# Two recurrences in narrow bf16 products: sixteen zero columns ahead of the parts of h, and the last gate's products moved to the end of a step

## The chip, the cores and the metric

The kernel runs on one core of a Trainium2 chip. The metric is the device time of one execution in microseconds (us). Three runs of the kernel before gave a median of 3034.11 us (3032.83 to 3043.35).

## What is computed

The reference is a model of two layers on x of shape (4, 512, 256), in fp32:

```python
x = x + attn0(cond0(x, c))        # gated state-space mixer, chunked
x = x + ffn0(cond2_0(x, c))       # recurrence A, then a mixture of 1 shared + 7 routed experts
x = x + attn1(cond1(x, c))        # recurrence B, then a time-mixing layer
x = x + ffn1(cond2_1(x))          # modulated weights, then a tree of 8 x 255 gated nodes
```

The change concerns the two recurrences, each of 512 steps for 4 sequences and 256 channels.

Recurrence A (`_L0_cond2_ref`), with fused = sigmoid([x_t, h] w_W + w_b) split into two gates, hidden and output:

```python
memory = x_t @ wx_W + wx_b + hidden * (h @ wh_W + wh_b)
h = output * h + (1 - output) * tanh(memory)
```

Recurrence B (`_L1_cond_ref`), with gates f, o, g = x_t Wk + h Wr:

```python
c = c * sigmoid(f) + (1 - sigmoid(f)) * tanh(g)
h = sigmoid(o) * tanh(c)
```

Step t+1 needs h of step t. B reads the output of the experts, which read the output of A.

## The kernel before

**Stages.** The mixer of the first layer runs over the four sequences (to about 320 us). Then come 17 slots of 32 steps (`slot`): slot i does the steps of A for its 32 time steps and, between them one by one, the steps of B for the 32 time steps of slot i-1, and after them the experts, router and input projections for the 128 tokens (32 steps x 4 sequences) that A has just produced. So slot 0 has A alone, slot 16 has B alone, and 15 slots have both (480 pairs of a step of A and a step of B). The last stage (from about 2700 us) is the second layer's time mixing and its tree.

**A step on PE (`step`, products on L683).** The channels lie on 128 partitions in two halves (KD = 2). The state h in fp32 is split into SPL = 3 bf16 parts: h rounded, the rest, the rest of the rest. The weights are split in the same way (`wA3`, `wB3`). Part 2 of the weights meets part 0 of h alone, part 1 meets parts 0 and 1, part 0 meets all three. With 4 sequences, a product thus streams 4, 8 or 12 columns past a 128x128 load of weights. There are 6 tiles of 128 gate channels (MG = 6), 2 halves of the contraction and 3 parts, so 36 products a step. The tiles lie in groups, each with a PSUM bank of its own: A has (tiles 0-3) and (4-5), B has (0-1), (2-3) and (4-5). PE waits for each part of h (A_h, A_rest, A_lo, or B_h, B_rest, B_lo), and signals (A_pre, B_pre) when a group is complete. The order was: part 2 of all groups; part 1 and 0 of the first group, signal; then part 1 and 0 of each further group, signal.

**Inputs of the steps.** A PSUM bank holds QUAD = 4 steps: per tile and step one column block for each part of h and one for the input term, which DVE copies in ahead (`a_bring` L1287, `b_bring` L1332), every four steps.

**DVE and ACT.** DVE sums the column blocks of a group with a tensor_reduce (`total`, L1251; `a_sum` writes XsA, `b_sum` writes smB), ACT takes sigmoids and tanhs (A: L963, L965, L966, L968; B: L972, L973, L975, L977, L979), DVE does the scans and products (L1292 for cA, hfA and cB; `a_keep` L1309, `b_keep` L1343, `b_out` L1353) and splits the new h (`a_rest` L1319, `a_low` L1323, `b_rest` L1357, `b_low` L1361). Every engine works in the order written. On DVE, one pair is:

```python
b_out(m-1); a_sum(n,s,0); b_rest(m); a_sum(n,s,1); b_low(m); a_cand(n); a_keep(n)
b_sum(m,s,0); a_out(n); b_sum(m,s,1); a_rest(n+1); b_keep(m); b_sum(m,s,2); a_low(n+1); b_cell(m)
```

POOL copies each new h away (L410, L415).

**Experts.** Router (L706), gate and up products (L742), down products (L754), spreading of routing weights (L715) and input projections (L653) are fp32 products of up to 128 columns, on PE back to back.

Of the kernel before, what the change touches and what calls it, by code (L numbers as in the profile page):

```python
# [16 lines left out]
BF16 = mybir.dt.bfloat16  # L17
U32 = mybir.dt.uint32
ALU = mybir.AluOpType
ACT = mybir.ActivationFunctionType  # L20
AX = mybir.AxisListType

P = 128
B, T, D = 4, 512, 256
KD = D // P
# [13 lines left out]
CT_ = SL * B  # L39
NSLOT = T // SL  # L40
SPL = 3
MG = 3 * KD
COLS_A, COLS_B = (4, 5, 0, 1, 2, 3), (0, 1, 4, 5, 2, 3)

# [7 lines left out]
QUAD = 4  # L52
# [12 lines left out]
def build(nc, d, out):  # L65
    ctx = ExitStack()
    with ctx:
        def sb(name, shape, dt=F32):
            return ctx.enter_context(nc.sbuf_tensor(name, shape, dt))
# [4 lines left out]
        def wait(eng, s, v):  # L74

            if isinstance(v, int) and v <= 0:
                return
            eng.wait_ge(s, v)

        ps = ctx.enter_context(nc.psum_tensor("ps", [P, 8, 512], F32))  # L80
# [16 lines left out]
        wA3 = sb("wA3", [P, SPL, KD, 3 * D], BF16)  # L97
        wBx = sb("wBx", [P, KD, 3 * D])
        wB3 = sb("wB3", [P, SPL, KD, 3 * D], BF16)
        bA = sb("bA", [P, MG + KD])  # L100
# [6 lines left out]
        XsB = sb("XsB", [P, MG, CT_])  # L107
# [22 lines left out]

        hfA, hfB = (sb(n, [P, SPL * KD * B * z]) for n, z in (("hfA", 2), ("hfB", 1)))
        hA3 = hfA[:].rearrange("p (a k b z) -> p a k b z", a=SPL, k=KD, b=B)
        hB3 = hfB[:].rearrange("p (a k b) -> p a k b", a=SPL, k=KD)
        topA = hfA[:].bitcast(BF16).rearrange("p (a k b z) -> p a k b z", a=SPL, k=KD, b=B)[:, :, :, :, 3]
        topB = hfB[:].bitcast(BF16).rearrange("p (a k b z) -> p a k b z", a=SPL, k=KD, b=B)[:, :, :, :, 1]
        sA = sb("sA", [P, 2 * KD, B, 2])
        smB = sb("smB", [P, MG, B])
        sB = sb("sB", [P, 2 * KD, B])  # L140
# [53 lines left out]
        def rest(e):  # L194
# [24 lines left out]
        fin, kS, vS, kp, pd, ev, mm, k1, q, er, tS, tB, num = (  # L219
            v[n].rearrange("p (k t) -> p k t", k=KD)  # L220
            for n in ("fin", "kS", "vS", "kp", "pd", "ev", "mm", "k1", "q", "er", "tS", "tB", "num"))
# [144 lines left out]
        def _(pool):  # L366
# [7 lines left out]
            nc.gpsimd.memset(uB[:], 0.0).then_inc(c_set, 1)  # L374
            nc.gpsimd.memset(uA[:], 0.0).then_inc(c_set, 1)
            nc.gpsimd.memset(xr[:, :, TOK:], 0.0).then_inc(c_set, 1)
            nc.gpsimd.memset(gates1[:, KD * B:], 1.0).then_inc(c_set, 1)
            pool.wait_ge(c_set, 11)

            nc.gpsimd.affine_select(out=ident[:], in_=ident[:], compare_op=ALU.not_equal, fill=1.0, base=0,  # L380
                                    pattern=[[-1, P]], channel_multiplier=1).then_inc(c_set, 1)
# [97 lines left out]
            done = 2  # L479
# [20 lines left out]
        def _(pe):  # L500
# [15 lines left out]


            pe.wait_ge(d_p0, 16 * 5)
            pe.wait_ge(c_set, 15)
            bdt = ps[:, 7, 0:UN * 72].rearrange("p (c n) -> p c n", c=UN)  # L520

            def x_proj(g, u_ready):
# [9 lines left out]
            for it in range(1, B + 1):  # L532
# [101 lines left out]
                for m in range(KD):  # L634
                    for k in range(KI):
# [1 line left out]
                last.then_inc(p_out, 1)  # L637


            YA, YB = ([(lo, hi, ps[:, j, 0:(hi - lo) * QUAD * (SPL + 1) * B].rearrange("p (m q a b) -> p m q a b", q=QUAD,  # L640
                                                                                        a=SPL + 1, b=B))
                       for j, lo, hi in banks] for banks in (((0, 0, 4), (3, 4, MG)), ((1, 0, 2), (5, 2, 4), (6, 4, MG))))
            XG = ps[:, 5].rearrange("p (m t) -> p m t", t=CT_)
            XCA = ps[:, 6, 0:KD * CT_].rearrange("p (m t) -> p m t", t=CT_)
# [26 lines left out]
            def step(i, s, w3, cols, h3, Y, x_in, ready, done):  # L671

                n, q = SL * i + s + 1, s % QUAD
                if q == 0:
                    wait(pe, x_in, len(Y) * (QS * i + s // QUAD + 1))

                def products(part, groups):

                    parts = SPL - part
                    for lo, hi, y in groups:  # L680
                        for m in range(lo, hi):
                            for k in range(KD):
                                last = mm_(y[:, m - lo, q, 0:parts], w3[:, part, k, cols[m] * P:(cols[m] + 1) * P],  # L683
                                           h3[:, 0:parts, k], start=part == 2 and m == lo and k == 0,
                                           stop=part == 0 and k == KD - 1, skip_group_check=True)
                    return last

                wait(pe, ready[0], n)
                products(2, Y)
                wait(pe, ready[1], n)  # L690
                products(1, Y[0:1])
                wait(pe, ready[2], n)
                products(0, Y[0:1]).then_inc(done, 1)
                for group in Y[1:]:
                    products(1, [group])
                    products(0, [group]).then_inc(done, 1)

            hAt = hA[:].rearrange("p k s b -> p k (s b)")

# [72 lines left out]
            def slot(i, a=True, b=True, first=False):  # L772
                for s in range(SL):
                    if a:
                        step(i, s, wA3, COLS_A, topA, YA, A_x, (A_h, A_rest, A_lo), A_pre)
                    if b:
                        step(i - 1, s, wB3, COLS_B, topB, YB, B_x, (B_h, B_rest, B_lo), B_pre)
                if a:
                    experts(i, first)
            pe.wait_ge(d_rec, 16 * 8)  # L780
# [312 lines left out]
        def _(dve):  # L1093
# [8 lines left out]
            dve.wait_ge(g_sig, KD)  # L1102
            ts(gate1, gate1, 1.0, None, ALU.add).then_inc(v_na, 1)
            dve.wait_ge(v_na, 2)
            dve.wait_ge(c_set, 15)
            bdt = ps[:, 7, 0:UN * 72].rearrange("p (c n) -> p c n", c=UN)
            totP = ps[:, 7, 320:320 + UN * NH].rearrange("p (c h) -> p c h", c=UN)

# [32 lines left out]
            for it in range(1, B + 1):  # L1141
# [98 lines left out]
                for k in range(KD):  # L1240
# [1 line left out]
                       xT[:, k, bass.ds(it - 1, 1)].rearrange("p b t -> p (b t)"), ALU.add).then_inc(v_x1, 1)  # L1242


            YA, YB = ([(lo, hi, ps[:, j, 0:(hi - lo) * QUAD * (SPL + 1) * B].rearrange("p (m q a b) -> p m q a b", q=QUAD,
                                                                                        a=SPL + 1, b=B))
                       for j, lo, hi in banks] for banks in (((0, 0, 4), (3, 4, MG)), ((1, 0, 2), (5, 2, 4), (6, 4, MG))))

            def total(y, s, sums):

                return nc.vector.tensor_reduce(sums, y[:, :, s % QUAD].rearrange("p m a b -> p m b a"), AX.X, ALU.add)  # L1251

            def a_bias():

                dve.wait_ge(d_rec, 16 * 8)
                for j in range(QUAD):
                    nc.vector.tensor_copy(YA[0][2][:, 0:KD, j, SPL], bA[:, 0:KD].unsqueeze(2).to_broadcast([P, KD, B]))

            def over_steps(ap, m):

# [20 lines left out]
            def a_bring(c, s):  # L1281


                wait(dve, A_xe, 2 * c + 1)
                wait(dve, A_sm, 2 * (SL * c + s))
                for Y, m in ((YA[0][2][:, KD:], KD), (YA[1][2], 2 * KD)):
                    nc.vector.tensor_copy(Y[:, :, :, SPL].rearrange("p m q b -> p q m b"),  # L1287
                                          XsA[:, s:s + QUAD, m:m + KD, :, 1]).then_inc(A_x, 1)

            def pairs(out, factors, terms):  # L1290
# [35 lines left out]
            def b_bring(c, s):  # L1326
                if s == 0:
                    wait(dve, A_xe, 2 * c + 4)
                    wait(dve, B_xe, 2 * c + 2)
                wait(dve, B_sm if s else B_lo, 3 * (SL * c + s) if s else SL * c + 1)  # L1330
                for lo, hi, y in YB:
                    nc.vector.tensor_copy(y[:, :, :, SPL], XsB[:, lo:hi, s * B:(s + QUAD) * B].rearrange("p m (q b) -> p m q b", b=B)  # L1332
                                          ).then_inc(B_x, 1)

            def b_sum(n, s, g):
# [414 lines left out]
```

## Time and profile before

| | |
|---|---|
| median of the runs | 3034.11 us |
| profiled execution | 3041.54 us, span 3039.8 us |
| mean granted TensorE clock | 0.774 of 2.4 GHz |
| PE busy | 2819.4 us (93%), 48252 products |
| DVE busy | 1870.1 us (62%) |
| ACT busy | 1145.8 us (38%) |
| chain that ended last | PE 75%, DVE 17%, issue 4%, ACT 3% |
| products of the steps (L683) | 24% of that chain |
| gate and up products (L742) | 22% |

Busy PE means that a product is somewhere in the pipeline; it does not mean that columns stream. The granted clock is 1.0 for 2.4 GHz and 0.5 for 1.2 GHz; values between are means over a stretch. In 40 slices of the span the clock goes up and down with the slots:

```profile
PE   6889589999999999999999999999999999539999
PEclk8988685959586867778685959586867768669999
```

### The profile page before, as it was taken

The page shows a single profiled execution, that of the slowest core. Times are in us where ns is not written, and L with a number is a line of the kernel's source. Part 1 is how long each engine was busy: PE and PEld are TensorE (multiplying, and loading weights), DVE is VectorE, ACT ScalarE, POOL GpSimd, SP SyncE. Part 2 cuts the span into 40 slices and gives each one's busy share as a digit, 9 for nine tenths or more (in the row PEclk, how much of TensorE's full clock was granted, in tenths as well). Part 3 has the DMA queues.
Part 4 walks back from the last instruction along what each step waited for, and adds up shares of the span by engine and source line. Part 5 has one row for each costly group of instructions (what it writes and reads, how often), then busy time and mean ns, then how long its engine had stood idle before and what let it go on. Part 6 is the DMA issues. An engine that isn't in the chain of part 4 may idle for free.

```text
span 3039.8 us, 117378 instructions
## 1 busy us (share of the span) xinstructions
PE 2819.4 (93%) x48252; PEld 2473.7 (81%) x48252; DVE 1870.1 (62%) x10192; ACT 1145.8 (38%) x5347; POOL 370.6 (12%) x1215
## 2 busy tenths in 40 slices
PE   6889589999999999999999999999999999539999
PEld 4555489999999999999999999999999999514443
DVE  5776647484747566565748484757566565566763
ACT  2333216262525344343526162535344353323331
POOL 3000001010101111111101010101011111042200
PEclk8988685959586867778685959586867768669999
DMA  2000700000000000000000000000000000200000
GB/s 99 1 1 1 230 2 4 2 5 2 4 2 4 3 3 3 3 4 3 4 2 4 2 4 2 4 2 4 3 3 3 3 4 2 75 1 0 7 7 14
DMA packets 26068, 39.94 MB, mean 13 GB/s; under 512 B 8129, under 2 KB 18617, under 8 KB 25273
## 3 DMA queue, kind: packets, MB, share of 16 engines
q1 hardware_dynamic: 25529, 32.42, 3.2%
q8 instruction: 379, 6.21, 0.9%
q14 instruction: 160, 1.31, 0.1%
HBM read 30.32 MB, written 2.10 MB: 11 GB/s over the span
## 4 chain that ended last, share of the span: by engine, by line
PE 75%; DVE 17%; issue 4%; ACT 3%; POOL 1%; DMA 0%; DVEq 0%; SPq 0%; POOLq 0%; ACTq 0%
PE ps L683 24%; PE ps L742 22%; PE ps L754 10%; PE ps L840 4%; PE ps L857 3%; PE ps L808 3%; PE ps L653 2%; DVE smB L1251 2%; DVE XsA L1251 2%; DVE hfA L1292 1%; DVE hfB L1353 1%; ACT sB L977 1%; PE ps L636 1%; PE ps L527 1%; ACT tBc L979 1%
## 5 line engine op out<-in xcount | busy, mean ns | idle before, releaser
L683 PE MATMUL ps<-hfA,wA 128*128 128x4 bf16 (+2 forms) x18432 | 574.8, 169 | 62.2 <-DVE hfA L1292 37.3
L683 PE MATMUL ps<-hfB,wB 128*128 128x4 bf16 (+2 forms) x18432 | 581.9, 169 | 38.1 <-DVE hfB L1353 34.1
L683 PEld LDWEIGHTS ps<-hfA,wA 128*128 128x128 bf16 x18432 | 532.8, 104 | 103.4 <-DVE hfA L1292 34.3
L683 PEld LDWEIGHTS ps<-hfB,wB 128*128 128x128 bf16 x18432 | 537.8, 104 | 60.7 <-DVE hfB L1353 28.6
L1413 DVE TENSOR_TENSOR sgM<-sgM,ps 128x256 f32<-128x256 f32 x352 | 148.3, 421 | 592.8 <-ACT sgM L985 592.8
L742 PE MATMUL ps<-hA,arena 128*128 128x128 f32 x3392 | 471.7, 290 | 0.0
L742 PEld LDWEIGHTS ps<-hA,arena 128*128 128x128 f32 x3392 | 441.8, 206 | 0.0
L985 ACT ACTIVATE sgM<-ps 128x256 f32<-128x256 f32 x352 | 135.2, 384 | 797.5 <-PE ps L742 797.5
L754 PE MATMUL ps<-hE,arena 128*128 128x128 f32 x2816 | 372.0, 275 | 0.0
L754 PEld LDWEIGHTS ps<-hE,arena 128*128 128x128 f32 x2816 | 342.8, 192 | 0.0
L742 PE MATMUL ps<-hW,arena 128*128 128x128 f32 x2240 | 299.8, 275 | 0.0
L1251 DVE TENSOR_REDUCE smB<-ps 128x8 f32<-128x32 f32 x1536 | 280.0, 182 | 24.0 <-PE ps L683 14.9
L742 PEld LDWEIGHTS ps<-hW,arena 128*128 128x128 f32 x2240 | 274.6, 192 | 0.0
L410 POOL COPY hA<-hfA 128x8 f32<-128x8 f32 x512 | 98.3, 192 | 1132.5 <-DVE hfA L1292 1132.5
L1251 DVE TENSOR_REDUCE XsA<-ps 128x16 f32<-128x64 f32 (+1 forms) x1024 | 205.5, 206 | 23.4 <-PE ps L683 21.8
L963 ACT ACTIVATE sA<-XsA 128x8 f32<-128x8 f32 x512 | 107.5, 210 | 292.2 <-DVE XsA L1251 292.2
L1353 DVE TENSOR_TENSOR hfB<-sB,tBc 128x8 f32<-128x8 f32 x512 | 86.0, 168 | 146.8 <-ACT tBc L979 138.9
L428 POOL TENSOR_TENSOR hW<-hA,wB 128x256 f32<-128x256 f32 x112 | 81.1, 730 | 696.5 <-PE ps L742 559.5
L415 POOL COPY hBall<-hfB 128x8 f32<-128x8 f32 x512 | 99.0, 193 | 511.9 <-DVE hfB L1353 511.9
L1417 DVE TENSOR_TENSOR hE<-sgM,ps 128x256 f32<-128x256 f32 x352 | 148.0, 420 | 12.0
L972 ACT ACTIVATE sB<-smB 128x8 f32<-128x8 f32 x512 | 106.5, 208 | 119.8 <-DVE smB L1251 113.9
L977 ACT ACTIVATE sB<-smB 128x8 f32<-128x8 f32 x512 | 106.9, 209 | 48.6 <-DVE smB L1251 4.6
(254 smaller groups left out, 3588.6 us busy)
## 6 DMA issues: line engine op xcount, KB each, us to landing
arena<-in_rg SPq DMA_DIRECT2D x7, 640.0 KB, 7.4
arena<-in_ru SPq DMA_DIRECT2D x7, 640.0 KB, 7.9
arena<-in_rd SPq DMA_DIRECT2D x7, 640.0 KB, 8.0
arena<-in_xT SPq DMA_DIRECT2D x2, 1024.0 KB, 8.0
outT<-arena SPq DMA_DIRECT2D x8, 256.0 KB, 2.5
arena<-in_fWinT SPq DMA_DIRECT2D x1, 2040.0 KB
arena<-in_WinT SPq DMA_DIRECT2D x1, 1160.0 KB, 9.7
arena<-in_fWoutT SPq DMA_DIRECT2D x1, 1024.0 KB
```

The costliest lines, as they stand in the source:

```text
L683: last = mm_(y[:, m - lo, q, 0:parts], w3[:, part, k, cols[m] * P:(cols[m] + 1) * P], h3[:, 0:parts, k], start=part == 2 and m == lo and k ...
L742: last = mm_(bank[:, 2 * up + j], w, x[:, k], start=k == 0, stop=k == KD - 1)
L754: last = mm_(AC[:, m], w[:, m * P:(m + 1) * P], hE[:, n % 2, j], start=n == 0 and j == 0 and m == 0, stop=n == ITEMS - 1 and j == 1, skip_ ...
L840: last = mm_(ps[0:HALF[h], h], winF[:, k, half(t, h)], y2[j % 2][:, k], start=k == 0, stop=k == KD - 1)
L963: fn(sA[:, 0:KD, :, 1], XsA[:, s, KD:2 * KD, :, 0], ACT.Sigmoid).then_inc(A_sig, 1)
L972: fn(sB[:, 0:KD], smB[:, 0:KD], ACT.Sigmoid).then_inc(B_sig, 1)
L977: fn(sB[:, KD:], smB[:, 2 * KD:], ACT.Sigmoid).then_inc(B_in, 1)
L985: fn(sgM[:, n % 2], ps[:, 2 + n % 2, 0:2 * CT_], ACT.Sigmoid).then_inc(M_sig, 1)
L1251: return nc.vector.tensor_reduce(sums, y[:, :, s % QUAD].rearrange("p m a b -> p m b a"), AX.X, ALU.add)
L1353: tt(hB3[:, 0], sB[:, KD:], tBc[:], ALU.mult).then_inc(B_h, 1)
L1413: tt(sgM[:, n % 2], sgM[:, n % 2], src[:, 0:2 * CT_], ALU.mult).then_inc(M_hg, 1)
L1417: last = tt(h2, sgM[:, n % 2], src[:, 2 * CT_:], ALU.mult)
```

## The change

The buffers of h (hfA, hfB) get PAD = 4 more blocks of columns ahead of the three parts, zeroed once by two memsets on POOL at the start. Every product of a step streams these 16 zero columns too: 20, 24 or 28 columns instead of 4, 8 or 12. Their results go to PSUM columns of their own, which nobody reads: the sums on DVE start behind them. A bank now holds 4 tiles x 4 steps x 8 blocks x 4 sequences = 512 columns, which is all of it. The input term moves to block SEED = 7. The two counts of the setup semaphore follow.

The order of a step's products changes as well: the groups ahead of the last (`inner`) get part 2, part 1 and part 0, with a signal after part 0 of each; then the last group gets its parts 2, 1 and 0 and the last signal.

```diff
--- before.py
+++ after.py
@@ -39,6 +39,8 @@
 CT_ = SL * B
 NSLOT = T // SL
 SPL = 3
+PAD = 4
+SEED = PAD + SPL
 MG = 3 * KD
 COLS_A, COLS_B = (4, 5, 0, 1, 2, 3), (0, 1, 4, 5, 2, 3)
 
@@ -130,11 +132,12 @@
 
 
 
-        hfA, hfB = (sb(n, [P, SPL * KD * B * z]) for n, z in (("hfA", 2), ("hfB", 1)))
-        hA3 = hfA[:].rearrange("p (a k b z) -> p a k b z", a=SPL, k=KD, b=B)
-        hB3 = hfB[:].rearrange("p (a k b) -> p a k b", a=SPL, k=KD)
-        topA = hfA[:].bitcast(BF16).rearrange("p (a k b z) -> p a k b z", a=SPL, k=KD, b=B)[:, :, :, :, 3]
-        topB = hfB[:].bitcast(BF16).rearrange("p (a k b z) -> p a k b z", a=SPL, k=KD, b=B)[:, :, :, :, 1]
+        hfA, hfB = (sb(n, [P, SEED * KD * B * z]) for n, z in (("hfA", 2), ("hfB", 1)))
+        hA3 = hfA[:].rearrange("p (a k b z) -> p a k b z", a=SEED, k=KD, b=B)[:, PAD:]
+        hB3 = hfB[:].rearrange("p (a k b) -> p a k b", a=SEED, k=KD)[:, PAD:]
+        colsA = hfA[:].bitcast(BF16).rearrange("p (a k b z) -> p a k b z", a=SEED, k=KD, b=B)[:, :, :, :, 3]
+        colsB = hfB[:].bitcast(BF16).rearrange("p (a k b z) -> p a k b z", a=SEED, k=KD, b=B)[:, :, :, :, 1]
+        topA, topB = colsA[:, PAD:], colsB[:, PAD:]
         sA = sb("sA", [P, 2 * KD, B, 2])
         smB = sb("smB", [P, MG, B])
         sB = sb("sB", [P, 2 * KD, B])
@@ -374,8 +377,10 @@
             nc.gpsimd.memset(uB[:], 0.0).then_inc(c_set, 1)
             nc.gpsimd.memset(uA[:], 0.0).then_inc(c_set, 1)
             nc.gpsimd.memset(xr[:, :, TOK:], 0.0).then_inc(c_set, 1)
+            nc.gpsimd.memset(hfA[:], 0.0).then_inc(c_set, 1)
+            nc.gpsimd.memset(hfB[:], 0.0).then_inc(c_set, 1)
             nc.gpsimd.memset(gates1[:, KD * B:], 1.0).then_inc(c_set, 1)
-            pool.wait_ge(c_set, 11)
+            pool.wait_ge(c_set, 13)
 
             nc.gpsimd.affine_select(out=ident[:], in_=ident[:], compare_op=ALU.not_equal, fill=1.0, base=0,
                                     pattern=[[-1, P]], channel_multiplier=1).then_inc(c_set, 1)
@@ -516,7 +521,7 @@
 
 
             pe.wait_ge(d_p0, 16 * 5)
-            pe.wait_ge(c_set, 15)
+            pe.wait_ge(c_set, 17)
             bdt = ps[:, 7, 0:UN * 72].rearrange("p (c n) -> p c n", c=UN)
 
             def x_proj(g, u_ready):
@@ -637,8 +642,8 @@
                 last.then_inc(p_out, 1)
 
 
-            YA, YB = ([(lo, hi, ps[:, j, 0:(hi - lo) * QUAD * (SPL + 1) * B].rearrange("p (m q a b) -> p m q a b", q=QUAD,
-                                                                                        a=SPL + 1, b=B))
+            YA, YB = ([(lo, hi, ps[:, j, 0:(hi - lo) * QUAD * (SEED + 1) * B].rearrange("p (m q a b) -> p m q a b", q=QUAD,
+                                                                                         a=SEED + 1, b=B))
                        for j, lo, hi in banks] for banks in (((0, 0, 4), (3, 4, MG)), ((1, 0, 2), (5, 2, 4), (6, 4, MG))))
             XG = ps[:, 5].rearrange("p (m t) -> p m t", t=CT_)
             XCA = ps[:, 6, 0:KD * CT_].rearrange("p (m t) -> p m t", t=CT_)
@@ -676,7 +681,7 @@
 
                 def products(part, groups):
 
-                    parts = SPL - part
+                    parts = SEED - part
                     for lo, hi, y in groups:
                         for m in range(lo, hi):
                             for k in range(KD):
@@ -685,15 +690,17 @@
                                            stop=part == 0 and k == KD - 1, skip_group_check=True)
                     return last
 
+                inner = Y[0:len(Y) - 1]
                 wait(pe, ready[0], n)
-                products(2, Y)
+                products(2, inner)
                 wait(pe, ready[1], n)
-                products(1, Y[0:1])
+                products(1, inner)
                 wait(pe, ready[2], n)
-                products(0, Y[0:1]).then_inc(done, 1)
-                for group in Y[1:]:
-                    products(1, [group])
+                for group in inner:
                     products(0, [group]).then_inc(done, 1)
+                for part in (2, 1):
+                    products(part, Y[-1:])
+                products(0, Y[-1:]).then_inc(done, 1)
 
             hAt = hA[:].rearrange("p k s b -> p k (s b)")
 
@@ -772,9 +779,9 @@
             def slot(i, a=True, b=True, first=False):
                 for s in range(SL):
                     if a:
-                        step(i, s, wA3, COLS_A, topA, YA, A_x, (A_h, A_rest, A_lo), A_pre)
+                        step(i, s, wA3, COLS_A, colsA, YA, A_x, (A_h, A_rest, A_lo), A_pre)
                     if b:
-                        step(i - 1, s, wB3, COLS_B, topB, YB, B_x, (B_h, B_rest, B_lo), B_pre)
+                        step(i - 1, s, wB3, COLS_B, colsB, YB, B_x, (B_h, B_rest, B_lo), B_pre)
                 if a:
                     experts(i, first)
             pe.wait_ge(d_rec, 16 * 8)
@@ -1102,7 +1109,7 @@
             dve.wait_ge(g_sig, KD)
             ts(gate1, gate1, 1.0, None, ALU.add).then_inc(v_na, 1)
             dve.wait_ge(v_na, 2)
-            dve.wait_ge(c_set, 15)
+            dve.wait_ge(c_set, 17)
             bdt = ps[:, 7, 0:UN * 72].rearrange("p (c n) -> p c n", c=UN)
             totP = ps[:, 7, 320:320 + UN * NH].rearrange("p (c h) -> p c h", c=UN)
 
@@ -1242,19 +1249,19 @@
                        xT[:, k, bass.ds(it - 1, 1)].rearrange("p b t -> p (b t)"), ALU.add).then_inc(v_x1, 1)
 
 
-            YA, YB = ([(lo, hi, ps[:, j, 0:(hi - lo) * QUAD * (SPL + 1) * B].rearrange("p (m q a b) -> p m q a b", q=QUAD,
-                                                                                        a=SPL + 1, b=B))
+            YA, YB = ([(lo, hi, ps[:, j, 0:(hi - lo) * QUAD * (SEED + 1) * B].rearrange("p (m q a b) -> p m q a b", q=QUAD,
+                                                                                         a=SEED + 1, b=B))
                        for j, lo, hi in banks] for banks in (((0, 0, 4), (3, 4, MG)), ((1, 0, 2), (5, 2, 4), (6, 4, MG))))
 
             def total(y, s, sums):
 
-                return nc.vector.tensor_reduce(sums, y[:, :, s % QUAD].rearrange("p m a b -> p m b a"), AX.X, ALU.add)
+                return nc.vector.tensor_reduce(sums, y[:, :, s % QUAD, PAD:].rearrange("p m a b -> p m b a"), AX.X, ALU.add)
 
             def a_bias():
 
                 dve.wait_ge(d_rec, 16 * 8)
                 for j in range(QUAD):
-                    nc.vector.tensor_copy(YA[0][2][:, 0:KD, j, SPL], bA[:, 0:KD].unsqueeze(2).to_broadcast([P, KD, B]))
+                    nc.vector.tensor_copy(YA[0][2][:, 0:KD, j, SEED], bA[:, 0:KD].unsqueeze(2).to_broadcast([P, KD, B]))
 
             def over_steps(ap, m):
 
@@ -1284,7 +1291,7 @@
                 wait(dve, A_xe, 2 * c + 1)
                 wait(dve, A_sm, 2 * (SL * c + s))
                 for Y, m in ((YA[0][2][:, KD:], KD), (YA[1][2], 2 * KD)):
-                    nc.vector.tensor_copy(Y[:, :, :, SPL].rearrange("p m q b -> p q m b"),
+                    nc.vector.tensor_copy(Y[:, :, :, SEED].rearrange("p m q b -> p q m b"),
                                           XsA[:, s:s + QUAD, m:m + KD, :, 1]).then_inc(A_x, 1)
 
             def pairs(out, factors, terms):
@@ -1329,7 +1336,7 @@
                     wait(dve, B_xe, 2 * c + 2)
                 wait(dve, B_sm if s else B_lo, 3 * (SL * c + s) if s else SL * c + 1)
                 for lo, hi, y in YB:
-                    nc.vector.tensor_copy(y[:, :, :, SPL], XsB[:, lo:hi, s * B:(s + QUAD) * B].rearrange("p m (q b) -> p m q b", b=B)
+                    nc.vector.tensor_copy(y[:, :, :, SEED], XsB[:, lo:hi, s * B:(s + QUAD) * B].rearrange("p m (q b) -> p m q b", b=B)
                                           ).then_inc(B_x, 1)
 
             def b_sum(n, s, g):
```

## Rows read from the trace of the kernel before

**Rows 1.** The page's costliest groups: busy us, mean ns | idle before it.

```profile
L683 PE MATMUL ps<-hfA,wA 128*128 128x4 bf16 (+2 forms) x18432 | 574.8, 169 | 62.2 <-DVE hfA L1292 37.3
```

**Rows 2.** Windows (us from:to, length, busy and count by engine, PEclk, DMA share, GB/s).

```profile
250.60:254.00 3.40, 3.40 (x31) 3.16 (x30) 2.93 (x5) 0.00 (x0) 0.00 (x0) 1.00 0.00 0
254.00:257.40 3.40, 3.40 (x9) 1.51 (x9) 3.25 (x7) 2.22 (x4) 0.00 (x0) 0.50 0.00 0
465.60:469.00 3.40, 3.21 (x116) 2.93 (x113) 2.73 (x23) 2.21 (x13) 0.39 (x2) 1.00 0.00 0
469.00:472.40 3.40, 3.31 (x114) 3.10 (x111) 2.73 (x23) 2.40 (x15) 0.57 (x3) 0.51 0.02 5
540.70:544.10 3.40, 3.40 (x17) 3.40 (x17) 2.27 (x12) 0.38 (x1) 0.00 (x0) 0.50 0.00 0
```

**Rows 3.** Chain that ended last (start us, us, what), first products of the experts.

```profile
537.76 1.02 PE ps L706 x4
538.78 6.28 PE ps L742 x32
...
547.52 1.79 PE ps L742 x16
...
681.14 5.14 PE ps L742 x32
```

**Rows 4.** Timeline, half clock (start us, us, engine, line, what), two pairs of steps.

```profile
520.08 0.17 DVE L1353 TENSOR_TENSOR hfB<-sB,tBc 128x8 f32<-128x8 f32 x1
...
522.39 0.17 DVE L1353 TENSOR_TENSOR hfB<-sB,tBc 128x8 f32<-128x8 f32 x1 [0.34 <-ACT tBc L979]
522.49 0.22 DVE L1251 TENSOR_REDUCE XsA<-ps 128x16 f32<-128x64 f32 x1
...
522.61 1.14 PE L683 MATMUL ps<-hfB,wB 128*128 128x4 bf16 x36
...
522.71 0.19 DVE L1251 TENSOR_REDUCE XsA<-ps 128x8 f32<-128x32 f32 x1
...
522.83 0.17 DVE L1361 TENSOR_TENSOR hfB<-hfB 128x8 f32<-128x8 f32 x1
...
523.22 0.21 ACT L968 ACTIVATE yA<-cA 128x8 f32<-128x8 f32 x1
523.36 0.19 DVE L1251 TENSOR_REDUCE smB<-ps 128x8 f32<-128x32 f32 x1
523.53 0.19 DVE L1292 TENSOR_TENSOR_SCAN hfA<-uA,yA 128x16 f32<-128x16 f32 x1
523.59 0.21 ACT L972 ACTIVATE sB<-smB 128x8 f32<-128x8 f32 x1 [0.16 <-DVE smB L1251]
...
523.78 1.12 PE L683 MATMUL ps<-hfA,wA 128*128 128x4 bf16 x36
523.84 0.21 ACT L975 ACTIVATE yB<-smB 128x8 f32<-128x8 f32 x1
...
523.92 0.18 DVE L1251 TENSOR_REDUCE smB<-ps 128x8 f32<-128x32 f32 x1
524.02 0.16 DVE L1323 TENSOR_TENSOR hfA<-hfA 128x8 f32<-128x8 f32 x1
524.09 0.18 DVE L1292 TENSOR_TENSOR_SCAN cB<-uB,yB 128x16 f32<-128x16 f32 x1
...
524.31 0.21 ACT L979 ACTIVATE tBc<-cB 128x8 f32<-128x8 f32 x1
524.62 0.17 DVE L1353 TENSOR_TENSOR hfB<-sB,tBc 128x8 f32<-128x8 f32 x1 [0.34 <-ACT tBc L979]
```

**Rows 5.** Timeline of one pair of steps at full clock.

```profile
609.26 0.19 DVE L1292 TENSOR_TENSOR_SCAN hfA<-uA,yA 128x16 f32<-128x16 f32 x1
...
609.51 1.06 PE L683 MATMUL ps<-hfA,wA 128*128 128x4 bf16 x36
...
611.46 0.19 DVE L1292 TENSOR_TENSOR_SCAN hfA<-uA,yA 128x16 f32<-128x16 f32 x1
```

## Prediction

> **What bounds the kernel now.** I read the page first for shares, then the windows for the clock, then one pair of steps in the timeline, row by row. The page gives PE 93% busy, and its costliest groups are the narrow products of the steps, with a mean of 169 ns for one [rows 1]. That mean is a latency: the products are pipelined, so the group says nothing of what one costs. The windows are the second view. At the start of a slot's steps PE is busy 3.21 of 3.40 us at a granted clock of 1.00, in the next stretch 3.31 of 3.40 at 0.51, so the clock has fallen from 2.4 to 1.2 GHz while PE had something in flight nearly all the time [rows 2]. It stays there to the end of the steps and rises only inside the experts.
>
> What the fall costs is to be read at two places. In the experts PE is the bound: 32 fp32 products take 6.28 us (5.14 in the next slot) while the clock is still low for most of them, and 16 take 1.79 at full clock, so 3.58 for 32 [rows 3]. In the steps the fall costs nearly nothing. One pair (a step of A, a step of B) takes 522.39 to 524.62, 2.23 us, at half clock [rows 4], and 609.26 to 611.46, 2.20 us, at full clock [rows 5]. The 36 products of a step take 1.12 us at half clock and 1.06 at full [rows 4, 5]; less the 0.17 of the last, 35 spacings are 0.95 and 0.89, so 27 and 25 ns. Twice the clock is worth 1.7 ns a product.
>
> What does bound a pair? Follow it without PE [rows 4]: h of B (L1353, 522.39), sum of A's first gates (522.49), through sigmoid and scan to the tanh (L968, 523.22), h of A (523.53), the tanh of B (L975, 523.84), B's cell (524.09), its tanh (L979, 524.31), h of B (524.62). Each starts within about 0.1 us of the end of the one before. This ring of DVE and ACT holds no product at all, and the 2.20 of the full clock is its length. The rings through PE are as long: h of A ends at 523.72, PE starts A at 523.78, and after its 28th product (27 spacings, 0.73) plus some 0.2 the first sum of A follows, which is where it stands.
>
> **The change, part by part.** *Sixteen columns.* A product streams 20, 24 or 28 columns instead of 4, 8 or 12, 24 instead of 8 in the mean. PE issues the same 72 products a pair, each with its own load of 128x128 weights. The router's four fp32 products of 7 columns take 1.02 us [rows 3], and 17 fp32 products of 128 columns fill 3.40, 0.20 each, at the same half clock [rows 2]: the many columns cost no more than the few, so the weights set the pace and the columns pass beside them. What a bf16 column costs alone no row shows: 12 fit into 27 ns, so at most 2.2 ns each, and 28 at most 63, which gives the added stream a price of 0 to 36 ns a product. I take 0, by the router's row; the cover is the load of the weights. The fp32 products of 128 columns give 0.20/128 = 1.6 ns a column, two cycles of 1.2 GHz; at one cycle for bf16 (an estimate from that row, half the width) 28 columns are 23 ns, just under the 27, and the last product of a step ends 13 ns later.
>
> *The clock.* This is the edit's large term and no row decides it. Before the fall behind 254.0 us PE did 31 fp32 products of 64 and 8 columns (L539, L542) and was busy 3.40 of 3.40; before the rise at 544.1 it did 17 fp32 products of 128 columns back to back, also busy 3.40 of 3.40 [rows 2]. [...] In as long a stretch the changed steps do about 111 bf16 products of 24 columns, three times the columns of the stretch behind which the clock falls now. At one cycle a column against two they occupy the array for less time than the 17 products that came before the rise, and for not much more than the 31 before the fall; by count of columns alone they are above both. I take it that the clock falls as before, and keep the other as the first rival. The Trainium skill, TensorE: Matmul & The Clock Gate, "Why this matters for your kernels", says that keeping TensorE busy without long gaps gives the full clock; by that rule the old steps would run at full clock already and the columns could bring nothing, a sum of the reorder alone. The windows at 0.51 with PE busy throughout speak against the rule in that form.
>
> *The last gate's tiles last.* Before, A's step is 12 products of part 2, 8 and 8 for the inner gates (first signal after 28), then 8. Now it is 8, 8, 8 (signal after 24) and then all 12 of the last gate. B: signals after 20, 28, 36 become 20, 24, 36. The gain for A is 4 spacings, 0.11 us, ahead of its first sum. But PE still waits for each part of h, and the low part of A comes late: DVE has it at 524.02+0.16 = 524.18, PE can take it 0.06 later (as it does h: 523.72 to 523.78), at 524.24. From 523.78 the first 16 products are done by 524.21. So PE stands for about 0.03 and then has 20 products left, where it had 16. The 20th starts 19x0.027 = 0.51 later, at 524.75; about 0.22 after it the second sum of A can run, 524.97. It now runs at 522.71+2.23 = 524.94. Queued on DVE behind it are B's low part (+0.12, and 0.17 long, then 0.06 to PE) and, on PE behind that, B's first sum (3 spacings 0.08, then 0.22): 525.62, now 523.36+2.23 = 525.59. From there ACT's sigmoid L972 (+0.23), B's third sum (+0.33) and A's low part (+0.10): 526.28, against 524.02 a ring of 2.26 us. The gain at the first sum is lost, because the other ring holds h of B in any case, and this new ring is late by 0 to 0.03 at half clock. At full clock its 22 spacings are 0.04 shorter and the end 0.01, so 2.21, and the ring without PE (2.20) is the bound with it.
>
> One pair in four also has the copies of the next inputs in DVE's queue, and two waits in a row on PE: 520.08 to 522.39, 2.31 us [rows 4]. There the parts of h are earlier than PE, so four products fewer ahead of A's first sum and four more ahead of its second pull against each other: 0, with -0.09 (all of it goes, down to the ring) and +0.03 as ends. The 64 steps in which A or B runs alone I leave at 0, with 0.05 either way, 3 us.
>
> *The rest.* Two POOL memsets join the others in the first microseconds, under the loads that the first product waits for: 0 (a fraction of a microsecond if that cover went). The sums and copies read and write the same number of elements, shifted: 0.
>
> *Sum.* 15 slots x 32 = 480 combined pairs, 360 plain and 120 with copies. 360 x 0.01 = 4 us longer, 120 x 0 = 0. Ends: 360 x (-0.03 to +0.03) and 120 x (-0.09 to +0.03), so -22 to +14, and 3 for the steps alone. The profiled execution took 3041.5 us (span 3039.8), 7.4 above the median of the runs, 3034.1. 3041.5 + 4 - 7.4 = 3038 us, own range 3012 to 3055.
>
> **The rivals.** *The clock holds* (the change does what its columns can do). Then the plain pairs go to 2.20 (-0.03) and those with copies to about 2.23 (-0.08): 360 x 0.03 + 120 x 0.08 = 20 us. In the experts 32 products go from 5.14 or 6.28 to 3.58, 1.6 to 2.7, in the mean 2.1, and the router's 1.02 to about half, 0.5: 2.6 x 15 slots = 39 us. (Slot 0 has A alone, half the products, and I don't expect it to hold.) 3038 - 4 - 59 = 2975 us, 2955 to 2995. For it: three times the columns. Against it: the occupied time above, and that the ring of DVE and ACT keeps PE from issuing faster. The skill's page, section "HAM oscillation", offers padding a thin side as a remedy; that would be this case.
>
> *The columns don't hide.* At half clock the estimate leaves little: 23 ns under 27. If a product takes part of its stream on top, the new ring has 22 such spacings, 0.022 us a pair for each ns, 10.6 us over 480 pairs. With the 4 of the forecast it decides from about 1.1 ns on, and 5 ns of it give 53 us, 3091 us. All of the 24 x 2.2 = 53 ns in the mean would make PE the bound, 72 x 0.053 = 3.8 us a pair, and 750 us, 3790. Against it: 7 and 128 columns at one price [rows 2, 3].
>
> **How the numbers follow.** Clock falls, columns hidden: 0.50. Clock holds: 0.38. Columns not hidden: 0.12. The likeliest is 3038. The range is 2955 to 3060: it takes in the first two and leaves out most of the third. A measurement of this kernel can tell about 0.5%, 15 us, from no change. Faster by more: the 0.38 and 0.06 of the first case (its low end), 0.44. Slower by more: 0.12 and 0.06 of the first case, 0.18. Within: 0.38.
>
> **What would show it.** In the profile after: the granted clock in the third and later stretch of the steps (0.5 for the forecast, 1.0 for the first rival), the first 32 products of the experts (about 6 us or 3.6), 36 products of a step in 1.12 us or more, and the second sum of A moving later against h of B while the first stays. The forecast is wrong if the clock in the steps reads 1.0, or if 36 products take over 1.2 us.

## The result, and the profile after

The changed kernel took **3058.03 us** (median of 5, 3050.60 to 3064.49) against 3037.03 of the kernel before on the same chip: ratio **1.0056 [1.0039, 1.0074]**, slower by some 17 us by this ratio and by 21 between the two medians. The profiled execution took 3057.88 us, span 3056.2, so it lies on its median, while the profiled execution of before (3041.54) lay 4.5 above the 3037.03. The two spans differ by 16.4 us, and that is what the traces can account for.

The page after: the granted clock over the 40 slices, and the steps' products of A (out<-in, shapes, count, busy and mean, idle before):

```profile
PEclk9888685959586867768685959586867768669999
...
L688 PE MATMUL ps<-hfA,wA 128*128 128x20 bf16 (+2 forms) x18432 | 618.8, 183 | 44.0 <-DVE hfA L1299 34.3
```

Windows of after, the same place of a slot as [rows 2] (stretch, its length, then PE, PEld, DVE, ACT, POOL busy with counts, granted clock, DMA share, GB/s):

```profile
464.60:468.00 3.40, 3.21 (x115) 2.97 (x112) 2.86 (x25) 2.48 (x15) 0.57 (x3) 1.00 0.02 5
468.00:471.40 3.40, 3.40 (x117) 3.29 (x114) 2.66 (x23) 2.11 (x13) 0.59 (x3) 0.55 0.02 5
471.40:531.40 60.00, 59.57 (x1887) 56.55 (x1884) 51.12 (x427) 37.38 (x237) 10.36 (x52) 0.50 0.02 5
```

The clock falls in the same stretch as before, to 0.55 and then 0.50. The slices of the page tell the same: 5 to 6 in the steps of every slot. The sixteen columns have not held it.

The chain of waits of after, beginnings of the experts in three slots (start, us, engine, tile, line, count), to be held against [rows 3]:

```profile
537.79 6.44 PE ps L749 x32
...
681.14 6.45 PE ps L749 x32
...
824.91 6.25 PE ps L749 x32
```

Before, the first 32 products of the experts took 6.28 in one slot and 5.14 in the next [rows 3], over 15 slots 4.99 to 6.59, mean 5.81. After, the same 15 slots lie between 6.18 and 6.57, mean 6.36.

The timeline of a pair after, at half clock, as in [rows 4] (L1360 writes h of B, L1258 are the sums, L1299 the scan that writes h of A, L1330 the low part of h of A):

```profile
521.30 0.17 DVE L1360 TENSOR_TENSOR hfB<-sB,tBc 128x8 f32<-128x8 f32 x1 [0.35 <-ACT tBc L986]
521.39 0.22 DVE L1258 TENSOR_REDUCE XsA<-ps 128x16 f32<-128x64 f32 x1
...
521.53 1.17 PE L688 MATMUL ps<-hfB,wB 128*128 128x20 bf16 x36
...
521.66 0.19 DVE L1258 TENSOR_REDUCE XsA<-ps 128x8 f32<-128x32 f32 x1
...
522.31 0.19 DVE L1258 TENSOR_REDUCE smB<-ps 128x8 f32<-128x32 f32 x1
522.42 0.19 DVE L1299 TENSOR_TENSOR_SCAN hfA<-uA,yA 128x16 f32<-128x16 f32 x1
...
522.66 1.22 PE L688 MATMUL ps<-hfA,wA 128*128 128x20 bf16 x36
...
522.96 0.16 DVE L1330 TENSOR_TENSOR hfA<-hfA 128x8 f32<-128x8 f32 x1
...
523.56 0.17 DVE L1360 TENSOR_TENSOR hfB<-sB,tBc 128x8 f32<-128x8 f32 x1 [0.34 <-ACT tBc L986]
```

This pair takes 521.30 to 523.56, 2.26 us (2.23 in [rows 4]). From h of B to A's first sum it is 0.09, before 0.10: nothing gained there. To A's second sum it is 0.36, before 0.32, and to B's first sum 1.01, before 0.97. A's 36 products take 1.22 us, before 1.12. PE starts them at 522.66; the low part of A is ready at 523.12 and PE can have it at 523.18. The 17th product, the first that needs it, starts 87 ns after the 16th instead of the usual 27, so PE stands for 0.06 where the forecast had 0.03.

Where the 16.4 us lie, summed over the slots from the same rows in both traces (first product of A's first step, last h of A, next slot's first product):

| us | steps with A and B, 15 slots | steps of A alone, slot 0 | experts, 15 slots | mean of one experts part |
|---|---|---|---|---|
| before | 1088.4 | 72.2 | 1044.1 | 69.6 |
| after | 1098.7 | 69.9 | 1052.0 | 70.1 |
| difference | +10.3 | -2.3 | +7.9 | +0.5 |

The rest of the span gives +0.5. In the steps 10.3 over 480 pairs is 0.021 us a pair; the plain pairs (the 360 without copies of inputs) went from a median of 2.238 to 2.267. A alone went from 2.24 to 2.17 us a step, the one place where the new order pays.

The experts' part follows the moment at which the clock rises to 1.00 again. Counted from the last h of A, the rise comes after 4.24 us in the slot of before whose experts part is shortest (68.75) and after 7.87 in the longest (70.63). Over the 75 experts parts of the five kernels whose clock falls in every slot (before, after, columns alone, order alone, eight columns) the part is 66.75 us + 0.476 times the delay of the rise, with no part more than 0.15 us off that line. The mean delay is 6.00 us before and 7.12 after; 1.12 x 0.476 x 15 = 8.0, which is the whole of the +7.9. So nothing in the experts themselves got dearer.

Why the rise comes late after is read from its distances. Before, the rises of two successive slots lie 143.36 us apart ten times and a shorter time five times; the slots last 142.17 in the mean, so the rise comes now early, now late in the experts. After, all 15 distances are 143.36, and the slots last 143.38 in the mean: the rise keeps its place in the slot, and the place happens to be a late one. The 0.02 us more a pair thus brought 8 us more by an accident of the slot's length.

### The profile page after: what moved, and what is told of

It is laid out like the page before. It is cut to its first block, busy times and chain, and to the rows that moved or that the text cites. A ratio compares the mean times of both kernels' runs of the same rounds, so it can differ in the third digit from the quotient of the medians.

```text
span 3056.2 us, 117380 instructions
## 1 busy us (share of the span) xinstructions
PE 2861.7 (94%) x48252; PEld 2518.2 (82%) x48252; DVE 1862.1 (61%) x10192; ACT 1101.9 (36%) x5347; POOL 377.2 (12%) x1217
## 3 DMA queue, kind: packets, MB, share of 16 engines
q14 instruction: 161, 1.31, 0.1%
## 4 chain that ended last, share of the span: by engine, by line
PE 84%; DVE 10%; ACT 3%; issue 2%; POOL 1%; DMA 0%; DVEq 0%; SPq 0%; POOLq 0%; ACTq 0%
PE ps L688 32%; PE ps L749 22%; PE ps L761 10%; PE ps L847 4%; PE ps L864 3%; PE ps L658 3%; PE ps L815 3%; PE ps L532 1%; DVE smB L1258 1%; DVE XsA L1258 1%; PE ps L641 1%; DVE hfA L1299 1%; PE ps L559 1%; DVE arena L1175 1%; PE ps L722 1%
## 5 line engine op out<-in xcount | busy, mean ns | idle before, releaser
L688 PE MATMUL ps<-hfA,wA 128*128 128x20 bf16 (+2 forms) x18432 | 618.8, 183 | 44.0 <-DVE hfA L1299 34.3
L688 PEld LDWEIGHTS ps<-hfA,wA 128*128 128x128 bf16 x18432 | 559.8, 104 | 90.8 <-DVE hfA L1299 32.6
L688 PE MATMUL ps<-hfB,wB 128*128 128x20 bf16 (+2 forms) x18432 | 592.4, 182 | 35.7 <-DVE hfB L1360 33.7
L749 PE MATMUL ps<-hA,arena 128*128 128x128 f32 x3392 | 480.4, 293 | 0.0
L749 PEld LDWEIGHTS ps<-hA,arena 128*128 128x128 f32 x3392 | 450.4, 210 | 0.0
L1258 DVE TENSOR_REDUCE smB<-ps 128x8 f32<-128x32 f32 x1536 | 275.8, 181 | 21.9 <-PE ps L688 14.1
L415 POOL COPY hA<-hfA 128x8 f32<-128x8 f32 x512 | 105.4, 206 | 1114.4 <-DVE hfA L1299 1114.4
L1258 DVE TENSOR_REDUCE XsA<-ps 128x16 f32<-128x64 f32 (+1 forms) x1024 | 208.9, 205 | 21.6 <-PE ps L688 18.1
L1360 DVE TENSOR_TENSOR hfB<-sB,tBc 128x8 f32<-128x8 f32 x512 | 85.8, 168 | 147.1 <-ACT tBc L986 139.2
```

Source lines behind the costliest of these rows:

```text
L415: nc.gpsimd.tensor_copy(hA[:, :, s], hA3[:, 0, :, :, 1]).then_inc(A_ring, 1)
L749: last = mm_(bank[:, 2 * up + j], w, x[:, k], start=k == 0, stop=k == KD - 1)
L1258: return nc.vector.tensor_reduce(sums, y[:, :, s % QUAD, PAD:].rearrange("p m a b -> p m b a"), AX.X, ALU.add)
```

## The experiments

**Theory.** The columns stream beside the weight load and cost nothing but the later end of the last product; they do not hold the clock; the new order puts PE behind the low part of A. **Rivals:** the columns cost by themselves, or the order costs nothing; and a clock that holds would bring the 59 us that the prediction worked out for it. The times of each run are held against the kernel before on the same chip, the traces all against the one trace of before.

*The columns alone, in the order of before.*

```diff
-                products(2, inner)
+                products(2, Y)
                 wait(pe, ready[1], n)
-                products(1, inner)
+                products(1, Y[0:1])
...
-                for part in (2, 1):
-                    products(part, Y[-1:])
-                products(0, Y[-1:]).then_inc(done, 1)
+                products(0, Y[0:1]).then_inc(done, 1)
+                for group in Y[1:]:
+                    products(1, [group])
+                    products(0, [group]).then_inc(done, 1)
```

> The sixteen zero columns alone, in the old order of products. My theory (the loss comes from the new order at the low clock, the columns themselves pass beside the loads of weights): the clock falls to 0.5 in the steps as before, products stay 27 ns apart, only the end of each last product is some 13 ns later, so a pair takes 2.24 to 2.26 us and the time is 0 to 10 us above the kernel before. Rival (the columns are what costs): the whole loss of the changed kernel, about +17 us, stands here too.

*The order alone:* the changed kernel without its columns.

```diff
-PAD = 4
+PAD_A, PAD_B = 0, 0
```

> The new order alone, with no added columns (4, 8 or 12 a product as before). My theory: PE stands for the low part of A ahead of its 17th product and has 20 products behind it, so the second sum of A comes later; the ring is the one of the changed kernel less twice the 13 ns of the longer last product, 2.24 to 2.27 us a pair: 0 to +12 us against the kernel before. Rival (the columns are what costs): no difference, and no stall ahead of the 17th product.

Columns alone: 3054.39 us against 3044.06, ratio 1.0032 [1.0020, 1.0044], 10 us slower. Order alone: 3039.48 against the same 3044.06, 0.9988 [0.9979, 0.9996], 4 us faster. So neither half makes the 21 us. The timeline of the kernel with the columns alone:

```profile
524.21 0.17 DVE L1359 TENSOR_TENSOR hfB<-sB,tBc 128x8 f32<-128x8 f32 x1 [0.35 <-ACT tBc L984]
...
525.71 1.12 PE L688 MATMUL ps<-hfA,wA 128*128 128x20 bf16 x36
...
526.46 0.17 DVE L1359 TENSOR_TENSOR hfB<-sB,tBc 128x8 f32<-128x8 f32 x1
```

and that of the kernel with the order alone:

```profile
520.67 0.17 DVE L1361 TENSOR_TENSOR hfB<-sB,tBc 128x8 f32<-128x8 f32 x1 [0.35 <-ACT tBc L986]
...
522.13 1.10 PE L688 MATMUL ps<-hfA,wA 128*128 128x4 bf16 x36
...
522.91 0.17 DVE L1361 TENSOR_TENSOR hfB<-sB,tBc 128x8 f32<-128x8 f32 x1
...
524.29 1.25 PE L688 MATMUL ps<-hfA,wA 128*128 128x4 bf16 x36
```

With the columns in the old order A's 36 products take the 1.12 us of before [rows 4], so 27 ns of spacing with 20 to 28 columns as with 4 to 12: the stream hides. With the new order and no columns they take 1.10 to 1.25, and the gap between the 16th and the 17th, where PE waits for the low part of A, has a median of 63 ns; it is 27 in the trace of before and with the columns alone, 91 in the changed kernel. The stall is the order's, and the columns lengthen it.

The order alone is no slower, though, and there the expectation missed. Its plain pairs have a median of 2.238 us, as before: the new ring just reaches the old, stall and all. Slot 0 gains 2.8 us, which is most of the 4. The columns alone cost 5.8 us in the pairs (2.253 plain, inside the expected 2.24 to 2.26) and 2.6 in the experts, the latter again by the clock's rise (mean delay 6.38 us). The two halves do not add up to the changed kernel: over the steps the columns alone give +5.8, the order alone -1.2, both together +10.3.

*Eight columns, in the new order* (`PAD_A, PAD_B = 2, 2`), a single execution:

> The changed kernel with eight zero columns instead of sixteen, new order, low clock. My theory (at 1.2 GHz each added column makes the end of a step's products 0.83 ns later, twice in the new ring): the median pair lies halfway between the run with the order alone and the changed kernel, 2.25 us; spacing of products 27 ns as before. Rival (the columns slow the issue of the products): 36 products take longer than the end of the last one explains.

It took 3041.59 us (before 3038.57). A plain pair and one beside it:

```profile
503.10 0.17 DVE L1361 TENSOR_TENSOR hfB<-sB,tBc 128x8 f32<-128x8 f32 x1 [0.34 <-ACT tBc L986]
...
505.36 0.17 DVE L1361 TENSOR_TENSOR hfB<-sB,tBc 128x8 f32<-128x8 f32 x1 [0.34 <-ACT tBc L986]
```

This pair is 2.26; the median of the plain pairs is 2.250, with 0 columns 2.238, with 16 2.267: about halfway, as expected. The cost of a pair grows with the columns, though the spacing of the products doesn't, which speaks against the rival.

*More columns for B:* 48 in front of B's parts, 16 in front of A's, order of before; and 48 for B with none for A.

```diff
-PAD = 4
+PAD_A, PAD_B = 4, 12      # second kernel: 0, 12
...
-                    parts = SEED - part
+                    parts = SPL + pad - part
```

> The old order, sixteen zero columns for A as in the change and forty-eight for B, whose banks have room for them: the mean product streams 40 columns instead of 24. My theory (zero columns do count, there were too few of them): the granted clock stays at 1.0 through the combined steps, the first 32 products of the experts take 3.6 us instead of about 6.4, pairs go to about 2.2 us: about 60 us faster than before, 2960 to 3000 us. Rival (zero columns in bf16 never raise the clock): 0.5 in the steps, B's products of 52 to 60 columns take about 47 ns each at 1.2 GHz instead of 27, some 0.7 us more a pair, about 3400 us.

> As the run with forty-eight columns for B, but A has none: the mean product streams 32 columns, between the changed kernel's 24 and the other run's 40. If the clock holds at 1.0 in the steps: 2960 to 3000 us, with A's products as before. If it falls to 0.5: B's products at about 47 ns each, some 0.7 us more a pair, about 3400 us. My theory leans to the first; the rival that zero columns never count gives the second.

48 and 16: 3038.45 us against 3044.06, 0.9981 [0.9972, 0.9990]. 48 and none: 3274.24, 1.0772 [1.0745, 1.0800]. The windows of the first, in the combined steps and in the last slot, where B runs alone:

```profile
472.00:532.00 60.00, 58.79 (x1903) 53.34 (x1899) 51.00 (x431) 39.67 (x236) 9.96 (x52) 1.00 0.02 5
2603.00:2663.00 60.00, 40.22 (x784) 37.20 (x785) 28.37 (x187) 17.54 (x107) 4.21 (x22) 0.50 0.10 31
```

Windows of the second, in the steps of two slots:

```profile
472.00:532.00 60.00, 58.96 (x1622) 56.40 (x1618) 44.97 (x368) 35.27 (x204) 8.65 (x45) 0.63 0.02 4
752.00:812.00 60.00, 58.94 (x1267) 56.23 (x1266) 37.03 (x250) 24.62 (x134) 6.31 (x29) 1.00 0.01 3
```

and its timeline:

```profile
501.52 1.86 PE L688 MATMUL ps<-hfB,wB 128*128 128x52 bf16 x36
503.20 1.14 PE L688 MATMUL ps<-hfA,wA 128*128 128x4 bf16 x36
```

So the first rival's clock does exist: with 48 and 16 columns it reads 1.00 in the combined steps. With 48 for B alone it falls in most slots, and there the columns show. B's 36 products take 1.86 us, the last one 0.23, so (1.86 - 0.23) / 35 = 47 ns each with 52 to 60 columns, 56 in the mean: a column is one cycle of 1.2 GHz (0.83 ns) once the columns take longer than the 27 ns. Here the expectation leaned to a clock that holds, and missed.

But the held clock brought 6 us, not 59. The timeline of the kernel with 48 and 16 columns, at the start of the experts (L711 router, L747 gate and up, L1372 to L1411 the choice of experts on DVE, L1419 and L1423 the hidden vector, L759 down) and with B alone:

```profile
540.15 0.61 PE L711 MATMUL ps<-wr,hA 128*128 128x7 f32 x4 [0.35 <-POOL hA L414]
540.62 3.82 PE L747 MATMUL ps<-hA,arena 128*128 128x128 f32 x32
541.13 0.16 DVE L1372 TENSOR_TENSOR lg<-ps,rb 128x7 f32<-128x7 f32 x1
...
544.70 0.17 DVE L1411 TENSOR_TENSOR wrt<-wrt 128x7 f32<-128x7 f32 x1
544.81 0.42 DVE L1419 TENSOR_TENSOR sgM<-sgM,ps 128x256 f32<-128x256 f32 x1
545.26 0.42 DVE L1423 TENSOR_TENSOR hE<-sgM,ps 128x256 f32<-128x256 f32 x1
545.74 1.16 PE L759 MATMUL ps<-hE,arena 128*128 128x128 f32 x8 [1.31 <-DVE hE L1423]
...
2642.31 1.86 PE L688 MATMUL ps<-hfB,wB 128*128 128x52 bf16 x36 [0.90 <-DVE hfB L1359]
```

The same place in the trace of before:

```profile
543.31 0.42 DVE L1417 TENSOR_TENSOR hE<-sgM,ps 128x256 f32<-128x256 f32 x1
...
544.90 1.06 PE L754 MATMUL ps<-hE,arena 128*128 128x128 f32 x8
```

Gate and up now take 3.82 us and the router 0.61, near the 3.58 and 0.5 that the rival had. But before, the hidden vector was ready at 543.73, 1.17 us ahead of the first down product; now PE stands 1.31 us for it. DVE makes the choice of experts first and the hidden vector after it, and the slow PE of before had covered that. Router to down went from 7.14 us (from the router's 537.76 [rows 3]) to 5.59 in this slot; over all slots the experts gained 14 us (1044.1 to 1030.0), not 39. The pairs gained 7, not 20. And B alone, at the low clock again, takes 2.76 us a step against 2.18: 32 x 0.58 = 18 us given back.

*The same without B's columns in the last slot.*

```diff
-                                last = mm_(y[:, m - lo, q, 0:parts], ...
+                                last = mm_(y[:, m - lo, q, skip:parts], ...
...
+    # skip = 0 if a else PAD_B, for B
```

> The run with forty-eight columns for B and sixteen for A, old order, but in the last slot, where B is alone and the clock low, its products leave the zero columns out. My theory: there a step went from 2.18 to 2.76 us for want of the clock, and goes back, 32 x 0.58 = 18 us; the clock still holds at 1.0 in the 15 combined slots: 0.7% faster than before, ratio 0.992 to 0.994. Rival: something else than the columns (code, queue) made the steps of B alone slow: no change against the run with the columns everywhere, ratio 0.998.

It took 3020.60 us against 3038.57, **0.9940 [0.9925, 0.9955]**. Windows in the combined steps, then two steps of B alone in its timeline:

```profile
472.00:532.00 60.00, 59.02 (x1925) 53.60 (x1922) 51.45 (x435) 40.18 (x240) 10.15 (x53) 1.00 0.02 5
```

```profile
2622.49 0.17 DVE L1359 TENSOR_TENSOR hfB<-sB,tBc 128x8 f32<-128x8 f32 x1 [0.34 <-ACT tBc L984]
...
2624.67 0.17 DVE L1359 TENSOR_TENSOR hfB<-sB,tBc 128x8 f32<-128x8 f32 x1 [0.34 <-ACT tBc L984]
```

B alone is back at 2.18 with the clock of the pairs still 1.00, and the steps of the last slot take 69.9 us against 87.3 with the columns. Against before, each on its own chip, the gain went from 6 us to 18.

*The new order on top of that,* and *the first hidden vector ahead of the choice of experts on DVE* (order of before in the steps):

```diff
 odds(c)
+hidden(c, 0)
 best(c)
 share(c)
-for n in range(ITEMS):
+for n in range(1, ITEMS):
     hidden(c, n)
```

> As the run with the lean last slot, in the new order (the last gate's tiles last). My theory: the new order costs only at the low clock, where the spacing and the ends of the products are longer; at 1.0 its ring is under the one without PE, so pairs stay at about 2.21 to 2.23 us and only the slot with A alone gains some 2 us: ratio 0.991 to 0.994. Rival: the new order costs in itself, some 10 us as it did on top of the columns in the changed kernel: 0.996 to 0.998.

> As the run with the lean last slot, and on DVE the first item's hidden products stand ahead of the choice of experts (max, index, shares) instead of behind it. My theory: with the clock held, the experts' start is bound by the router's chain on DVE, PE stands for over a microsecond ahead of the first down products; moved, they start about 1.4 us earlier, the weights' spread then waits for the shares, so 0.5 to 1 us a slot is won, 8 to 15 us: ratio 0.987 to 0.992. Rival (PE is the bound there): no change against the lean last slot, or a loss by the later shares: 0.993 to 0.996.

The first took 3024.59 us against 3038.57, 0.9949 [0.9935, 0.9964]: by the time it can't be told from the kernel without the new order. Its trace can. The pairs take 5.8 us more (1086.5 against 1080.7), slot 0 takes 2.6 less, and the gap ahead of A's 17th product is 82 ns against 25. The theory, that at full clock the new ring would lie under the one without PE, falls. Its timeline:

```profile
503.26 0.17 DVE L1361 TENSOR_TENSOR hfB<-sB,tBc 128x8 f32<-128x8 f32 x1 [0.34 <-ACT tBc L986]
...
504.62 1.16 PE L688 MATMUL ps<-hfA,wA 128*128 128x20 bf16 x36
...
505.49 0.17 DVE L1361 TENSOR_TENSOR hfB<-sB,tBc 128x8 f32<-128x8 f32 x1 [0.34 <-ACT tBc L986]
```

2.23 us, as many as before at half clock, where the order of before at full clock has a median of 2.217.

The second took 3011.30 us against 3038.57, **0.9908 [0.9893, 0.9923]**, and beats both kernels. The start of its experts:

```profile
541.89 0.61 PE L711 MATMUL ps<-wr,hA 128*128 128x7 f32 x4 [0.35 <-POOL hA L414]
...
545.30 0.42 DVE L1423 TENSOR_TENSOR hE<-sgM,ps 128x256 f32<-128x256 f32 x1
545.63 0.16 DVE L1391 MAX8 top<-pr 128x8 f32<-128x8 f32 x1
...
546.01 1.06 PE L759 MATMUL ps<-hE,arena 128*128 128x128 f32 x8
```

Router to down takes 4.12 us here, 5.59 in the slot shown without this edit. The experts are 9 us shorter over the 15 slots (1021.1 against 1030.1), which is the 9 us between the two medians. That is 0.6 us a slot of the 1.47 won at the first down products; what takes the rest was not followed. So the chain on DVE had kept back a part of the clock's gain in the experts, 9 us of the 25 between the rival's 39 and the 14 measured.

## Why the prediction was right and wrong

The forecast, 3038 us, was 20 too low. The time lies inside the stated range of 2955 to 3060, at its slow end, and 3 us outside the 3012 to 3055 that the forecast's own case (clock falls, columns hidden) had been given. "Faster by more than 0.5%" had been the likeliest outcome (0.44), "within 0.5%" had 0.38 and "slower by more" 0.18; the ratio is 1.0056 with an interval that reaches to both sides of 1.005.

- **What bounds a pair: borne out as to the clock.** With the clock at 1.00 and the order of before a plain pair takes 2.217 us, close to the 2.20 that was read as the ring of DVE and ACT, and twice the clock is worth 0.02 a pair. At half clock a ring through PE is as long, as the prediction had read too: there the columns lengthen a pair.
- **The clock falls: right,** 0.50 in the steps of after. The page TensorE: Matmul & The Clock Gate of the Trainium skill, section "HAM oscillation", was cited for padding as a remedy, and this case named as its case. What that section of the Trainium skill describes is PE left idle by DMA waits; here PE is busy 59.57 of 60.00 us at 0.50. These runs show the clock held only for 48 columns in front of B's parts with 16 in front of A's (1.00); 16 and 16 read 0.50, and 48 with none fell in most slots.
- **The columns' price: right in the spacing, and the term of the sum that failed.** Spacing stays 27 ns. The prediction did name that the last product of a step ends 13 ns later, and then put the columns into the sum at 0. (Its 1.6 ns for an fp32 column is no price of a column: the router's products of 7 columns start 214 ns apart at half clock, those of 128 columns 213. One cycle for a bf16 column is borne out by the 47 ns of 52 to 60 columns.) In the order of before the columns cost 15 ns a plain pair (2.238 to 2.253), about one such end; in the new order 29 ns (2.238 to 2.267), about two, and 12 ns with half the columns. The two ends would be those ahead of A's second sum and of B's first; the sizes fit, and no run takes the two apart.
- **The new order: the number of its ring was luck.** The working gave a ring of 2.26 against 2.23 with the columns at 0. The run that is just that, the order alone, has plain pairs of 2.238, as before. The 2.267 of the changed kernel comes only with the columns' ends, which the working had left out. The stall was put at 0.03 and is 0.04 in the median with the order alone and 0.06 with the columns: it was worked out with the low part of A where it stood before, 0.49 us after h of A begins, but in the new ring that part is itself queued on DVE behind B's sums and comes after 0.54. The sum then took 0.01 where the working had up to 0.03, and 0 for the pairs with copies, whose median went from 2.307 to 2.330. So the +4 of the forecast became +10.3.
- **A alone: inside its bounds,** -2.3 of a 3 either way.
- **The experts: a term that was missing.** The sum left them as they were, and they took 7.9 us more. The prediction had read 5.14 and 6.28 side by side, and not asked whether the change would move slots from the one to the other. It did, through the slot's length alone: the clock's rise came 6.7 to 7.6 us after the last h of A in every slot, where before it had come at 4.2 to 7.9. By the same line of 0.476 us for each us of delay the +2.6 of the columns alone and the +1.6 of the order alone are no price of an edit either. About half of the 16.4 us is thus an accident that the forecast had no term for.
- **Its test "36 products over 1.2 us" hit, for another reason.** A's have a median of 1.23, mostly by the stall (64 ns over the usual spacing), not by a slower stream.
- **The rival with the held clock: the clock's worth in PE was about right, in time too dear.** Not 59 us but 22 by the stages' sums (18 by the medians), in a kernel with more columns: pairs 8 of 20, experts 14 of 39. The step that failed took PE for the bound of the experts at any clock; it was so only as long as PE was slow.

Of the 21 us between the medians, some 5 are no more than where the profiled execution of before lay above its median.

## What to carry to other kernels

Padding that is to hold the clock is judged by the granted clock in the stretch, and dropped where the clock stays low anyway: there 52 to 60 columns took 47 ns a product instead of 27, and even the 16 that fit cost 15 to 29 ns a pair. Before a gain is counted for a faster engine, follow the other engines from the same start: here DVE's choice of experts had been covered by the slow PE, and moving the hidden vector ahead of it brought 9 us on top of the clock's 18. When work is moved to behind a wait, count the instructions that now follow the wait, and move the awaited value with the new ring rather than leave it where the old trace had it. And before a difference in a stage that starts at half clock is put down to an edit, compare the moments at which the clock rises: here they made 8 us.

## What was not expected of the hardware

With 48 columns for B and none for A one kernel shows both levels in the same steps: 0.63 in the stretch from 472 us, 1.00 in that from 752, with PE busy 58.96 and 58.94 of 60 us.
